# One-hot rows of a pair of edge groups: one compare of 512 columns in place of eight operations of 65 columns

## The diff under test

Before, `hot` made the one-hot rows of one group with four tensor-scalar operations: each compares 65 window numbers, laid out as 5 rows of 13 with a gap behind each, with the target number of a tile's edge, which is a scalar for each partition. It ran twice a step, and each group signalled once. After, `hot` makes the rows of both groups in one tensor-tensor operation through the helper `find_hits`: 512 results for each partition, with the 64 window numbers repeated for each of 8 tiles as one operand, and the 8 target numbers, each repeated 64 times, as the other. It runs once a step, between the two adds to the accumulators, and signals once. The rows of `onehot` go from 65 to 64 columns, and the table `split_ids` is gone.

```diff
-        split_ids = sb("split_ids", [P, W1 // IDS, IDS + 1])
-        onehot = sb("onehot", [P, 2, PAIR * TILES, W1])
+        onehot = sb("onehot", [P, 2, PAIR * TILES, W])
...
-                hot = onehot[:, (k - SUM_LAG) % 2, :, 0:W].rearrange("p (a t) w -> p t a w", a=PAIR)[:, t, :, :]
+                hot = onehot[:, (k - SUM_LAG) % 2, :, :].rearrange("p (a t) w -> p t a w", a=PAIR)[:, t, :, :]
...
-            def hot(g, k, q):
-
-                dst = dst_of(g * PAIR + q)
-                for t in range(TILES):
-                    made = nc.vector.tensor_scalar(
-                        onehot[:, (k - MSG_LAG) % 2, q * TILES + t, :].rearrange("p (a b) -> p a b", b=IDS),
-                        split_ids[:, :, 0:IDS], dst[:, t:t + 1], None, ALU.is_equal)
-                made.then_inc(onehot_ready, 1)
+            def hot(g, k):
+
+                dst = dst_e[:, bass.ds(g * PAIR, PAIR), :].rearrange("p a t -> p (a t)")
+                find_hits(onehot[:, (k - MSG_LAG) % 2, :, :], dst).then_inc(onehot_ready, 1)
 
             def hits(g, k):
 
-                dve.wait_ge(onehot_ready, (g + 1) * PAIR)
+                dve.wait_ge(onehot_ready, g + 1)
                 nc.vector.tensor_reduce(
                     found[:, (k - MSG_LAG) % BODY, :, 1, :],
-                    onehot[:, (k - MSG_LAG) % 2, :, 0:W].rearrange("p (q t) w -> p q w t", q=PAIR), AX_X, ALU.add)\
+                    onehot[:, (k - MSG_LAG) % 2, :, :].rearrange("p (q t) w -> p q w t", q=PAIR), AX_X, ALU.add)\
                     .then_inc(hits_ready, 1)
...
-                    hot(g, k, 0)
+                    hot(g, k)
                 if live(i, k, ADD_LAG):
                     g = s - ADD_LAG
                     dve.wait_ge(acc_added, g * PAIR + 1)
                     add_found(lows[1], (k - ADD_LAG) % BODY, 1).then_inc(acc_added, 1)
                 if live(i, k, MSG_LAG):
-                    hot(s - MSG_LAG, k, 1)
                     hits(s - MSG_LAG, k)
```

More of the change, by code:

```diff
@@ L67 @@
 SRC_AT = 7
-W1, IDS = W + 1, 13
 PART = (6, PAIR * TILES - 6)
@@ L190, in gnn_kernel @@
         raw_bank = psS[:, :]
-        raw_xT = onehot[:, 1, :, :].rearrange("p t w -> p (t w)")[:, 0:GE]
+        raw_xT = onehot[:, 1, :, :].rearrange("p t w -> p (t w)")
         wn1_in, weights_in, late_in, src_in, dst_in = (
@@ L470, in _ @@
             pool.iota(window_ids[:, :], pattern=[[1, W]], base=0, channel_multiplier=0,
-                      allow_small_or_imprecise_dtypes=True).then_inc(window_ids_ready, 1)
-            pool.iota(split_ids[:, :, :], pattern=[[IDS, W1 // IDS], [1, IDS + 1]], base=0, channel_multiplier=0,
                       allow_small_or_imprecise_dtypes=True).then_inc(window_ids_ready, 1)
@@ L1003, in _ @@
                 ids_part(b)
-            dve.wait_ge(window_ids_ready, 2)
+            dve.wait_ge(window_ids_ready, 1)
             dve.wait_ge(weights_in, 16 * N_WEIGHTS)
@@ L1141, in step @@
                     dve.wait_ge(sum_ps, PAIRS - 2)
-                    for q in range(PAIR):
-                        hot(PAIRS - 1, k + 1, q)
+                    hot(PAIRS - 1, k + 1)
                     hits(PAIRS - 1, k + 1)
```

## The program it belongs to

```python
ef = relu(edge_attr @ We1 + be1) @ We2 + be2          # per edge, 64 -> 128 -> 128
ef = ef * sigmoid(edge_weight[:, None] @ Wt + bt)
msg = relu(concatenate([x[src], ef], axis=1) @ Wn1 + bn1) @ Wn2 + bn2
out = segment_sum(msg, dst, num_segments=6250)        # sum over the edges of a node
y = layernorm(x + out + x)
```

## The kernel as it stood

| | before |
|---|---|
| measured time, median of 3 | 1063.79 us (1063.65 to 1064.85) |
| span of the profiled execution | 1405.6 us |
| PE busy | 975.4 us |
| DVE busy | 651.4 us |
| ACT busy | 582.0 us |
| POOL busy | 787.6 us |
| mean granted TensorE clock | 0.824 |
| chain that ended last: PE | 35% |
| chain: another core or an unknown queue | 29% |
| chain: ACT | 19% |
| chain: DVE | 3% |

### Its profile

One profiled execution on the slowest core, in us unless ns is written; L12 is line 12 of the kernel. 1 busy time (PEld: TensorE's weight loads), 2 busy tenths in 40 slices (PEclk: granted clock), 3 DMA queues, 4 the chain that ended last, 5 costly groups with the idle time before them and its releaser, 6 DMA issues.

```text
span 1405.6 us, 15476 instructions
## 1 busy us (share of the span) xinstructions
PE 975.4 (69%) x5031; PEld 704.8 (50%) x5032; DVE 651.4 (46%) x1688; ACT 582.0 (41%) x649; POOL 787.6 (56%) x841
## 2 busy tenths in 40 slices
PE   3547777686776767577578667678576857685775
PEld 3535455454555446455355545555454535453554
DVE  1425444445345445355345534545444535444446
ACT  1325434444444435344244443444344433442442
POOL 7270456655665565566566556556555656655640
PEclk8768978888798888789789888789788888887887
DMA  6433242333323324233242332433323324333310
GB/s 187 144 111 116 85 133 89 124 95 107 120 86 109 116 93 134 87 108 123 85 135 86 109 113 90 124 98 109 118 86 100 126 87 133 96 107 106 98 33 19
DMA packets 70435, 148.44 MB, mean 106 GB/s; under 512 B 17511, under 2 KB 45350, under 8 KB 63686
## 3 DMA queue, kind: packets, MB, share of 16 engines
q1 hardware_dynamic: 41126, 89.26, 18.7%
q0 software_dynamic: 26624, 54.58, 13.6%
q10 hardware_dynamic: 2592, 3.48, 0.7%
HBM read 140.85 MB, written 6.40 MB: 105 GB/s over the span
## 4 chain that ended last, share of the span: by engine, by line
PE 35%; another core or an unknown queue 29%; ACT 19%; issue 12%; DVE 3%; ACTq 1%; DMA 0%; DVEq 0%; SPq 0%
PE psS L748 11%; PE psM L790 8%; ACT tw L591 7%; PE psH L803 7%; PE psE L815 5%; ACT h L535 4%; ACT h L599 2%; ACT eaT L567 1%; ACT found L532 1%; ACT x_sb L612 1%; DVE efw L1090 1%; ACT staged_own L627 1%; PE psS L733 1%; PE psT L767 1%
## 5 line engine op out<-in xcount | busy, mean ns | idle before, releaser
L477 POOL DMA_INDIRECT gathered<-node_table,src_e x800 | 756.2, 945 | 563.8 <-DVE h L1069 284.0
L748 PE MATMUL psS<-onehot,h 128*128 128x128 f32 x1656 | 269.1, 329 | 180.2 <-ACT h L535 154.2
L599 ACT ACTIVATE h<-psH,be_c 128x1024 f32<-128x1024 f32 x104 | 115.8, 1114 | 615.3 <-remote 374.6
L748 PEld LDWEIGHTS psS<-onehot,h 128*128 128x128 f32 x1656 | 251.0, 239 | 199.3 <-issue 126.7
L1069 DVE TENSOR_TENSOR h<-psM,gathered 128x1024 f32<-128x1024 f32 (+1 forms) x104 | 122.7, 1182 | 475.5 <-remote 388.5
L815 PE MATMUL psE<-h,we 128*128 128x512 f32 x416 | 235.3, 687 | 16.4 <-issue 16.1
L790 PE MATMUL psM<-wn,efw 128*128 128x128 f32 x1664 | 227.4, 293 | 21.7 <-issue 15.8
L591 ACT ACTIVATE tw<-ew,bt_c,wt_c 128x1024 f32<-128x1024 f32 x104 | 234.0, 2251 | 7.8 <-DVE efw L1090 3.9
L790 PEld LDWEIGHTS psM<-wn,efw 128*128 128x128 f32 x1664 | 219.0, 211 | 16.1 <-issue 9.7
L1090 DVE SCALAR_TENSOR_TENSOR efw<-psE,be_c,tw 128x1024 f32<-128x1024 f32 x104 | 133.2, 1281 | 127.3 <-PE psE L815 80.3
L803 PE MATMUL psH<-eaT,we 64*128 64x512 f32 x416 | 150.1, 692 | 52.0 <-issue 51.8
(11 more groups left out here) (111 smaller groups left out, 357.1 us busy)
## 6 DMA issues: line engine op xcount, KB each, us to landing
ew<-in_edge_weight SPq DMA_DIRECT2D x52, 1024.0 KB
ea<-in_edge_attr SPq DMA_DIRECT2D x52, 512.0 KB
gathered<-node_table,src_e POOLq DMA_INDIRECT x800
x_sb<-in_x SPq DMA_DIRECT2D x6, 512.0 KB, 6.3
out_y<-x_sb ACTq DMA_DIRECT2D x12, 256.0 KB
node_table<-gathered SPq DMA_DIRECT2D x7, 256.0 KB, 2.0
node_table<-h SPq DMA_DIRECT2D x4, 256.0 KB
h<-in_x,raw_e POOLq DMA_INDIRECT x16
```

The source lines that it names most:

```text
L477: pool.indirect_dma_start(to, None, rows, bass.IndirectOffsetOnAxis(index, 0)).then_inc(landed, 16)
L599: nc.scalar.activation(h1[:, s % 2, :], psH[:, :, :].rearrange("p r e -> p (r e)"), ACT.Relu, bias=be1_c[:, :]).then_inc(h1_ready, 1)
L748: return nc.tensor.matmul(to, h[:, (k - SUM_LAG) % BODY * PAIR + q, t * C:(t + 1) * C], hot, start=(t == 0), stop=(t == TILES - 1))
```

## On the chip

New time over old: 1.0082, so slower.

The changed kernel takes 1073.89 us (median of 4, 1071.81 to 1075.35) against 1064.32 us for the kernel before on the same chip (median of 4). The ratio is 1.0082, with a 95% interval of 1.0069 to 1.0096: slower by 7 to 10 us.

A forecast was written before the change was run, and what follows sets the result against it. The prediction took GpSimd's gathers to bound the kernel. To 1063.8 us it added 9 us, half of a 19 us hold of gathers by the new compare, and nothing gained: 1073 us, range 1056 to 1098.

The forecast's parts named there:

- The step on what bounds the kernel: Behind the table, the 800 gathers set the pace at 1.19 us each; GpSimd has next to no slack.
- The step on VectorE's gain: At the compares, VectorE gains 1.5 us a pair, 154 us in all; 0 to 3 us on the path.
- The step on the port: At gathers starting during the new two-operand compare: held 0.19 us a pair, 19 us in all, half of it counted.
- The step on the counter-evidence: At the accumulator adds, also with two SBUF operands: gather spacing stays at 1.25 us, set against the 19 us.
- The other side's case: The port costs nothing; VectorE frees gather buffers 0.1 us earlier in each pair: 1054 us; chance of faster 0.15.

The follow-up runs named there:

- the undisturbed trace: The kernel before, with no edit, traced once more: 1063.07 us, with a span of 1061.3 us.
- the product: The kernel before, with a tensor-scalar multiply by 1.0 of one-hot rows (8 rows of 63) added behind the eight old compares in each pair: 1070.10 us, ratio 1.0052.

## Looking back

### Why the prediction was right, and which of its steps were not

**The main cause.** The kernel ends when GpSimd has issued its 800 gathers, one each 1.25 us with hardly a break from 44 us on (one wait of 1.5 us in the kernel before). A gather that starts while VectorE streams two operands from SBUF is held until that operation ends. The one compare of 512 columns streams two for 684 ns in each pair; the eight old compares, one tensor and a scalar each, didn't. In the changed kernel the compare held 43 gathers for up to 0.54 us, 12.5 us in sum, and the adds around it held 0.8 us more than before; the span of that execution was 12.0 us longer. Operations with one operand in SBUF and one from TensorE's output held none of the 169 gathers that started during them. With the compare added to the kernel before, nothing taken away, the time rose by 13.6 us, 1077.62 against 1064.04; with a reduction of 719 ns over one operand in its place it rose by 2.8 us, and the gathers' stretch was 2.8 us in sum, against 2.4 in the kernel before. With five gathers a pair in place of eight, where GpSimd has time to spare, the compare stretched gathers by 25.5 us, and the changed kernel was 15.0 us faster than its partner, 928.71 against 943.70. So the cost goes through GpSimd's string alone.

**The step on what bounds the kernel held.** The prediction said that the gathers set the pace with next to no slack, and VectorE does not. In the undisturbed trace GpSimd waits 4.3 us for buffers in the whole run, and without one gather in eight the kernel took 949.74 us, 114 us less. The number in it was off: the 1.19 us for each gather came from the first gather's start at 67.3 us, which belonged to an execution a third too long. Undisturbed, the first starts at 43.7 us, the last 16.1 us ahead of the end, and the spacing is 1.25 us, the same in both traces. The lesson is the one that the span beside the time gives: durations of VectorE's and GpSimd's operations carried over from such a trace, starts, waits and TensorE's durations, at a lower clock, didn't.

**The step on VectorE's gain held.** It said that of VectorE's saved time nearly nothing, 0 to 3 us, is on the path. VectorE was busy 99.8 us less, and GpSimd's one long wait, when the ring of buffers is full for the first time, and the time behind the last gather became 0.8 us shorter in sum. The saving itself was forecast too large, 154 us or 1.5 us a pair, from eight times the 271 ns of one compare; back to back the records overlap, and four old compares take 0.84 us. The row read beforehand had it, 173.8 us busy for 832 compares or 1.67 us a pair, so that 1.0 us a pair was to be saved. Most of the saved time became idle time ahead of `pre`, the add of the gathered rows, 336.1 us in place of 245.8.

**The step on the port was right in kind; the full term was too large, and the half of it that was entered too small.** It supposed that GpSimd can't read its indices while VectorE streams two operands, priced that at 57% of the pairs times 0.34 us, 19 us, and entered half of it, 9.5 us, for doubt. Measured, 43 gathers in 100 pairs were held by the compare, for 0.29 us in the mean: 12.5 us. The full term was too large since it took the compare's whole 0.68 us as held, where the first 0.12 us of a gather are not, and since it used a spacing of 1.19 us, not 1.25. With 0.56 us of hold and 1.25 us of spacing the same reckoning gives 45% of the pairs and 0.28 us, 12.5 us (an estimate from the traces' numbers). The halving was a weight for doubt and no mechanism; that it brought the sum to 1073 us beside the measured 1073.89 us was partly luck, as the traced execution was 12 us longer and the medians differ by 9.6.

**The step on the counter-evidence failed.** The prediction read two accumulator adds of 0.28 us, which have two operands in SBUF as well, and a gather spacing left at 1.25 us, as evidence against the port. The same trace had the opposite in 12 places, for instance:

```profile
376.52 0.28 DVE L1033 TENSOR_TENSOR acc<-acc,found 128x128 f32 x1
376.53 1.09 POOL L477 DMA_INDIRECT gathered<-node_table,src_e  x1 [0.30 <-issue]
```

The gather starts 0.01 us behind the add and lasts 0.15 us longer, to the add's end by the same rule (376.80 less 376.65). Which of the two starts first decides. The two adds that the prediction read started 0.37 and 0.07 us behind a gather's start, and such an add leaves the gather alone: in the five traces of the kernel before with eight gathers a pair, with nothing added or with the compare, the product or the reduction, 91 adds started 0.03 to 0.13 us behind a gather, and one of these gathers was stretched. The maximum of the gathers' durations, 1096 ns beside a median of 944, had told that something stretches them.

**What the hold is.** The Trainium skill, "SBUF — State Buffer", "Who interferes with whom", says that a VectorE instruction with two SBUF inputs contends with a GpSimd instruction that reads SBUF, and that one with at most one, outside the modes in which both ports serve one tensor, doesn't. The runs agree with both halves for an indirect gather: 12.5 us of stretch by the compare, none by the longer reduction. That it is the list of indices in SBUF that the gather waits to read fits the fixed 0.12 us, and it fits that the compare never held a gather near its end; but no run took the indices from elsewhere, so this part is argued and not shown.

**The other side's case.** That VectorE, done earlier, would free the buffers earlier and bring 1054 us did not come true, since GpSimd almost never waited for them (4.3 us in the whole run). Only with five gathers a pair, where it waits for them 250.9 us, did a faster VectorE bring time, 15.0 us.

### What to carry to other kernels

Where GpSimd's gathers set the pace, count VectorE's operations that read two tensors from SBUF, or that read one with both ports, by how long they last, and not by what they save VectorE: one of 684 ns a pair cost 12.5 us of gathers here, and its 100 us less of work for VectorE brought less than 1 us. Ask first which engine has no idle time but its own issue gap, and give an operation the form that leaves this engine alone, even if it takes more instructions. To see such a hold, look at the longest and the mean duration of an instruction whose work is always the same, not at a few places of the timeline.

### What the runs showed of the hardware that was not expected

- A gather of 128 rows takes GpSimd 0.944 us and a gap of 0.30 us: the median is 944 or 945 ns in every trace. What stretches it is a hold by VectorE. If VectorE's operation with two operands in SBUF was running when the gather started, the gather goes on as if it were 0.12 us old when that operation ends. If the operation started behind the gather, it mostly left it alone: in the kernel before with the compare added, 10 compares started 0.03 to 0.12 us behind a gather, and none of these gathers was stretched.
- Holds can join: with seven gathers a pair, one gather lasted 1.68 us, 0.74 us over the usual, with the compare and the add behind it both in its way.
- For the compare the hold goes one way. It lasts 674 to 700 ns in the changed kernel with gathers beside it all the time. For the product of 8 rows of 63 it goes both ways: 23 of 104 products, those that began 0.53 to 0.66 us behind a gather's start, were held until the gather was 1.19 us past its start, 3.7 us in sum, and 8 gathers were stretched by a product that began during them.
- The old compares, which read 5 rows of 13, stretched no gather: in the undisturbed trace of the kernel before 84 gathers started during one that was to run on, and none was stretched.
- With five gathers a pair the compare stretched 57 gathers by 0.45 us each, where it was 43 by 0.29 us with eight. Why it met them so early in its run wasn't tried; GpSimd then starts each pair's gathers behind `pre`, in step with VectorE.
